# Causal attention in a macaron block: mixes divided and split in their own PSUM bank, both turns of the near probabilities in the other bank, the output added before the low part

### What does this kernel compute?

```python
q = x @ Wq + bq                      # x is the layer-normalised input
kv = x @ Wkv + bkv
k, v = jnp.split(kv, [H * DQK], axis=-1)
q = _rope(q.reshape(b, s, H, DQK).transpose(0, 2, 1, 3))      # H = 16, DQK = DV = 64
k = _rope(k.reshape(b, s, H, DQK).transpose(0, 2, 1, 3))
v = v.reshape(b, s, H, DV).transpose(0, 2, 1, 3)
scores = jnp.einsum('bhqd,bhkd->bhqk', q, k) * (1.0 / np.sqrt(DQK))
scores = jnp.where(causal[None, None], scores, -jnp.inf)
probs = jax.nn.softmax(scores, axis=-1)
out = jnp.einsum('bhqk,bhkd->bhqd', probs, v)
out = out.transpose(0, 2, 1, 3).reshape(b, s, H * DV)
return out @ Wo + bo
```

### What does the change do?

The staging tile "on" goes away: the division writes back into the mix's own bank ps_p, and the high and the low part are read from there. Both turns now go to ps_z[1], one after the other: the first directly behind the scores, the second behind the mix, after ScalarE has copied the first away. The first turn's copy alternates between the old place in probT and a spare SBUF tile (the one that "on" used). ScalarE makes the first copy before the exponentials of query tile 3, and the high part of the queries and the second copy before those of query tile 2. On VectorE the low part is moved behind the output's addition, except in slot 5, and the mix of the next pair waits until the low part is done.

```diff
--- before.py
+++ after.py
@@ -1215,7 +1215,7 @@
             copy_p(unit(B // NB - 1, NB - 1), 1)
 
 
-def attention_phase(nc, io, g, sem, x_dram, out_dram, r_dram, last_dram, x_ready, ffn_sems, next_in, xin, xres, on):
+def attention_phase(nc, io, g, sem, x_dram, out_dram, r_dram, last_dram, x_ready, ffn_sems, next_in, xin, xres, spare):
 
 
 
@@ -1339,7 +1339,7 @@
         mix_bank = pb("ps_p", [P, S])
         scores_of = lambda qt: (ps_x[:, :, 0:P], ps_m[:], ps_x[:, :, P:S], ps_w[:])[qt]
         v_bank = lambda u: ps_z[1 if u % NP == X_TURN + 2 else 0]
-        turn_bank = (ps_z[1], mix_bank)
+        near = (probT[:, 0:START[1]], spare)
         out_bank = lambda w: mix_bank if (w + OUT0) % NP == X_TURN else ps_z[1]
         raw_wo = far[:].rearrange("p m b h a c -> p (m b h a c)")[:, 0:2048].rearrange("p (c n) -> p c n", c=PAIRS)
         of_head = lambda hh: slice(hh * ADH, (hh + 1) * ADH)
@@ -1549,14 +1549,13 @@
             def divide(j, p):
                 dve.wait_ge(pv_mm.sem, pv_mm.at(j, p + 1))
                 dve.wait_ge(spread_s.sem, spread_s.at(j, 32 * (p + 1)))
-                need(dve, ohi_s, j, p)
-                by_block = lambda ap: ap.rearrange("p (t b r) -> p t b r", t=TT, r=QUAD)
-                nc.vector.tensor_tensor(by_block(on[:]), by_block(mix_bank[:]), R[:, p % 2].rearrange("p b t r -> p t b r"), ALU.mult).then_inc(on_s.sem, 1)
+                by_block = mix_bank[:].rearrange("p (t b r) -> p t b r", t=TT, r=QUAD)
+                nc.vector.tensor_tensor(by_block, by_block, R[:, p % 2].rearrange("p b t r -> p t b r"), ALU.mult).then_inc(on_s.sem, 1)
 
             def low_part(j, p):
                 dve.wait_ge(ohi_s.sem, ohi_s.at(j, p + 1))
                 at = (p // 2) % 2, p % 2
-                nc.vector.tensor_tensor(oT[1][:, at[0], at[1], :], on[:], oT[0][:, at[0], at[1], :].bitcast(F32), ALU.subtract)\
+                nc.vector.tensor_tensor(oT[1][:, at[0], at[1], :], mix_bank[:], oT[0][:, at[0], at[1], :].bitcast(F32), ALU.subtract)\
                     .then_inc(olo_s.sem, 1)
 
             def slot(t):
@@ -1572,8 +1571,6 @@
                     divide(j, p - 2)
                 if t.has(p):
                     largest(j, p, MIDDLE)
-                if t.has(p - 2):
-                    low_part(j, p - 2)
                 if t.first and p == -1:
                     first_queries()
                     output_bias()
@@ -1582,10 +1579,14 @@
                     result(j, p - OUT0)
                 if t.has(p + 1):
                     query_low(j, p + 1)
+                if p == X_TURN and t.has(p - 2):
+                    low_part(j, p - 2)
                 if turning:
                     x_low(j + 1)
                 if t.output() and not early:
                     result(j, p - OUT0)
+                if p != X_TURN and t.has(p - 2):
+                    low_part(j, p - 2)
                 if p in (X_STATS, X_STATS + 1):
                     statistics(j + 1, range(2 * (p - X_STATS), 2 * (p - X_STATS) + 2))
                 if p == X_MOMENTS:
@@ -1650,15 +1651,20 @@
                 nc.scalar.copy(v[:, ck % 2, 2 * half:2 * half + 2, :], v_bank(u)[:].rearrange("p (t n) -> p t n", t=2))\
                     .then_inc(v_s.sem, 1)
 
-            def copy_pt(j, p, k):
+            def copy_near(j, p):
+                need(act, pv_mm, j, p - 1)
+                act.wait_ge(pt_mm.sem, pt_mm.at(j, NEAR * p + 1))
+                nc.scalar.copy(near[p % 2], ps_z[1][:]).then_inc(pta_s.sem, 1)
+
+            def copy_next(j, p):
                 need(act, pv_mm, j, p)
-                act.wait_ge(pt_mm.sem, pt_mm.at(j, NEAR * p + k + 1))
-                nc.scalar.copy(probT[:, START[k]:START[k + 1]], turn_bank[k][:, 0:START[k + 1] - START[k]]).then_inc(pta_s.sem, 1)
+                act.wait_ge(pt_mm.sem, pt_mm.at(j, NEAR * p + 2))
+                nc.scalar.copy(probT[:, START[1]:START[2]], ps_z[1][:, 0:START[2] - START[1]]).then_inc(pta_s.sem, 1)
 
             def high_part(j, p):
                 act.wait_ge(on_s.sem, on_s.at(j, p + 1))
                 need(act, wo_mm, j, 2 * (p // 2) - 2)
-                nc.scalar.copy(oT[0][:, (p // 2) % 2, p % 2, :], on[:]).then_inc(ohi_s.sem, 1)
+                nc.scalar.copy(oT[0][:, (p // 2) % 2, p % 2, :], mix_bank[:]).then_inc(ohi_s.sem, 1)
 
             def slot(t):
                 j, p = t.j, t.p
@@ -1670,22 +1676,22 @@
                     high(j, p + 1, 1)
                 if turning:
                     normalise(j + 1, (2,))
+                if t.has(p - 1):
+                    copy_near(j, p - 1)
                 if t.has(p):
                     exps(j, p, 3)
-                if t.has(p - 1):
-                    copy_pt(j, p - 1, 0)
                 if turning:
                     normalise(j + 1, (3,))
+                if t.has(p + 1):
+                    high(j, p + 1, 0)
+                if t.has(p - 1):
+                    copy_next(j, p - 1)
                 if t.has(p):
                     exps(j, p, 2)
                 if t.has(p - 2):
                     high_part(j, p - 2)
-                if t.has(p + 1):
-                    high(j, p + 1, 0)
                 for u in t.values()[0:1]:
                     values(j, u)
-                if t.has(p - 1):
-                    copy_pt(j, p - 1, 1)
                 for u in t.values()[1:]:
                     values(j, u)
                 if turning and not t.last:
@@ -1731,7 +1737,7 @@
                     if t.first:
                         need(pe, z_s[1], j, u)
                     if t.first or t.p == LEAD:
-                        need(pe, pta_s, j, NEAR * (u - 4) + 1)
+                        need(pe, pta_s, j, NEAR * (u - 3))
                 w = (wq, wk)[i]
                 products(ps_z[i][:], [[part[:, ch, at * P:(at + 1) * P] for ch in range(DC)] for part in w],
                          [[part[:, ch, :] for ch in range(DC)] for part in xT]).then_inc(z_mm[i].sem, 1)
@@ -1742,7 +1748,7 @@
                     part = z_s[1 if second else 0]
                     pe.wait_ge(part.sem, part.at(t.j, u + (1 if second else 2) if t.has(u + 1) else u + 1))
                     if second:
-                        pe.wait_ge(pta_s.sem, pta_s.at(t.j, NEAR * (t.p - 1) + 1))
+                        pe.wait_ge(pta_s.sem, pta_s.at(t.j, NEAR * t.p))
                 cols = slice((ck % 4) * 2 * P, (ck % 4 + 1) * 2 * P)
                 at = slice((2 * side + half) * P, (2 * side + half + 1) * P)
                 out = products(v_bank(u)[:, half * 2 * P:(half + 1) * 2 * P], [[part[:, ch, at] for ch in range(DC)] for part in xT],
@@ -1791,11 +1797,11 @@
                     else:
                         pe.wait_ge(xo_s.sem, xo_s.at(j, p + 1 - OUT0))
                 else:
-                    need(pe, on_s, j, p)
+                    pe.wait_ge(pta_s.sem, pta_s.at(j, NEAR * p + 1))
                 at = 0
                 for hh, kb in TURNS[k]:
                     for qt in range(kb, NEAR):
-                        last = nc.tensor.transpose(turn_bank[k][:, at:at + P], prob[:, p % 2, hh, PLACE[qt]][:, kb * P:(kb + 1) * P], g.ident[:])
+                        last = nc.tensor.transpose(ps_z[1][:, at:at + P], prob[:, p % 2, hh, PLACE[qt]][:, kb * P:(kb + 1) * P], g.ident[:])
                         at += P
                 last.then_inc(pt_mm.sem, 1)
 
@@ -1804,11 +1810,13 @@
                     pe.wait_ge(xo_s.sem, xo_s.at(j, X_TURN - OUT0 + 1))
                 pe.wait_ge(pta_s.sem, pta_s.at(j, NEAR * (p + 1)))
                 pe.wait_ge(turn_s.sem, turn_s.at(j, p + 1))
+                need(pe, olo_s, j, p)
                 pe.wait_ge(v_s.sem, v_s.at(j, 2 * (p // 2) + 2))
                 values_of = lambda kb, hh: v[:, (p // 2) % 2, kb, (p % 2) * P + hh * ADH:(p % 2) * P + (hh + 1) * ADH]
                 for kb in range(NEAR):
                     for hh in range(2):
-                        nc.tensor.matmul(mix_bank[of_head(hh), kb * P:NEAR * P], values_of(kb, hh), probT[:, OFF[hh, kb]:OFF[hh, kb] + WIDTH[kb]],
+                        src, at = (probT, OFF[hh, kb]) if kb else (near[p % 2], OFF[hh, kb])
+                        nc.tensor.matmul(mix_bank[of_head(hh), kb * P:NEAR * P], values_of(kb, hh), src[:, at:at + WIDTH[kb]],
                                          start=(kb == 0), stop=(kb == NEAR - 1))
                 for qt, at in sorted(FAR.items()):
                     for kb in range(qt + 1):
@@ -1822,9 +1830,9 @@
                 if k == 0:
                     pe.wait_ge(olo_s.sem, olo_s.at(t.j, 2 * grp + 2))
                     if t.at == X_TURN:
+                        pe.wait_ge(olo_s.sem, olo_s.at(t.j, t.p - 1))
+                    elif t.has(t.p - 1):
                         pe.wait_ge(pta_s.sem, pta_s.at(t.j, NEAR * t.p))
-                    elif t.has(t.p - 1):
-                        pe.wait_ge(pta_s.sem, pta_s.at(t.j, NEAR * (t.p - 1) + 1))
                     else:
```

(6 more changed lines are left out.)

### What did one profiled run look like?

The page is one execution under the profiler, slowest core; times in us unless marked ns, Lnnn a source line. Parts: engine busy times, 40 slices in busy tenths (PEclk is TensorE's granted clock), DMA queues, the critical chain, the costliest instruction groups (busy, mean ns, idle before and its releaser), DMA issues. The chain is left out here.

```text
span 2583.0 us, 55024 instructions
## 1 busy us (share of the span) xinstructions
PE 2293.5 (89%) x17624; PEld 1777.5 (69%) x17624; DVE 1957.4 (76%) x3128; ACT 1426.3 (55%) x3741; POOL 1493.8 (58%) x1268
## 2 busy tenths in 40 slices
PE   7986899789988989899889989999998978986998
PEld 5753577577777777777777777777777765752676
DVE  6741478488888888888898898888888876741576
ACT  2321444366776766666667767766676653321343
POOL 1100444578778787787777777877777831100342
PEclk9999999899999999999999999999999999998999
DMA  7369654478878888788788788887887876469443
GB/s 248 131 247 409 216 171 131 129 211 238 224 208 227 227 230 233 209 239 230 205 234 224 212 225 222 228 229 212 234 224 212 234 195 226 151 256 408 158 148 102
DMA packets 340247, 561.56 MB, mean 217 GB/s; under 512 B 63616, under 2 KB 274176, under 8 KB 338944
## 3 DMA queue, kind: packets, MB, share of 16 engines
q1 hardware_dynamic: 339968, 558.14, 73.6%
HBM read 329.42 MB, written 161.48 MB: 190 GB/s over the span
## 5 line engine op out<-in xcount | busy, mean ns | idle before, releaser
L1439 POOL TENSOR_TENSOR att_z_sb<-att_z_sb,att_cos 128x512 f32<-128x512 f32 x255 | 360.1, 1412 | 298.3 <-DMA att_zs<-att_z_sb 298.2
L1442 POOL TENSOR_TENSOR att_z_sb<-att_z_sb,att_zs 128x512 f32<-128x512 f32 x255 | 364.7, 1430 | 20.0
L1440 POOL TENSOR_TENSOR att_zs<-att_zs,att_sin 128x512 f32<-128x512 f32 x255 | 351.8, 1379 | 0.0
L1642 ACT ACTIVATE att_far<-att_ps_w,att_nmax 128x512 f32<-128x512 f32 x256 | 173.5, 683 | 245.4 <-DVE att_nmax L1535 211.8
L1547 DVE STREAM_TRANSPOSE att_farT<-att_got 128x1792 f32<-128x1792 f32 x128 | 261.0, 2039 | 62.2 <-DMA att_got<-last_tiles_blocks 61.4
L1816 PE MATMUL att_ps_p<-att_farT,att_v_sb 128*64 128x128 f32 x3584 | 220.8, 275 | 0.0
L1513 DVE TENSOR_TENSOR att_qT_lo<-att_z_sb,att_qT_hi 128x512 fp32r<-128x512 f32 x128 | 209.7, 1638 | 3.5 <-ACT att_qT_hi L1626 3.5
L1816 PEld LDWEIGHTS att_ps_p<-att_farT,att_v_sb 128*64 128x64 f32 x3584 | 203.2, 138 | 0.0
L1447 POOL TENSOR_TENSOR att_kT_lo<-att_z_sb,att_kT_hi 128x512 fp32r<-128x512 f32 x128 | 163.5, 1277 | 33.6 <-ACT att_kT_hi L1626 33.6
L1559 DVE TENSOR_TENSOR att_oT_lo<-sh_kT,att_oT_hi 128x512 fp32r<-128x512 f32 x128 | 144.9, 1132 | 44.9 <-ACT att_oT_hi L1661 40.6
L1055 POOL TENSOR_TENSOR com_b_kblk<-sh_blkmask,sh_kT 128x128 f32<-128x128 f32 x64 | 32.3, 525 | 243.3 <-POOLq L500 195.8
(11 more groups left out here) (247 smaller groups left out, 7142.2 us busy)
## 6 DMA issues: line engine op xcount, KB each, us to landing
last_tiles_blocks<-att_far SPq DMA_DIRECT2D x128, 896.0 KB, 6.4
att_got<-last_tiles_blocks SPq DMA_DIRECT2D x512, 224.0 KB, 4.3
att_zs<-att_z_sb SPq DMA_DIRECT2D x512, 128.0 KB, 2.7
att_R<-inverse_sums SPq DMA_DIRECT2D x256, 128.0 KB, 6.0
ffn_w<-in_e_W SPq DMA_DIRECT2D x30, 1024.0 KB, 9.6
ffn_wg<-in_e_Wg SPq DMA_DIRECT2D x24, 1024.0 KB, 13.3
x_normalised_transposed<-dis_b_xnT SPq DMA_DIRECT2D x32, 512.0 KB, 3.0
ffn_w<-in_e_W SPq DMA_DIRECT2D x32, 512.0 KB, 15.6
```

What stands on the lines that cost most here:

```text
L1439: nc.gpsimd.tensor_tensor(z[:, m, i, :], z[:, m, i, :], cos[:], ALU.mult)
L1440: nc.gpsimd.tensor_tensor(zs[:, m, i, :], zs[:, m, i, :], sin[:], ALU.mult).then_inc(sin_s[i].sem, 1)
L1442: nc.gpsimd.tensor_tensor(z[:, m, i, :], z[:, m, i, :], zs[:, m, i, :], ALU.add).then_inc(sum_s[i].sem, 1)
L1642: nc.scalar.activation(dst, src, ACT.Exp, bias=nmax[:, p % 2, qt, hh:hh + 1], accum_out=sums[:, p % 2, hh, qt:qt + 1]).then_inc(exp_s.sem, 1)
```

### How long did it take before?

| | |
|---|---|
| time, median of 3 runs | 2588.14 us (2583.92 to 2588.91) |
| time of the profiled execution | 2584.82 us |
| its span | 2583.0 us |
| TensorE (PE) busy | 2293.5 us (89%) |
| VectorE (DVE) busy | 1957.4 us (76%) |
| ScalarE (ACT) busy | 1426.3 us (55%) |
| GpSimd (POOL) busy | 1493.8 us (58%) |
| DMA | 561.56 MB, mean 217 GB/s |

### What was predicted before the run?

No engine alone was taken to bound it; a loop through K projection, scores, VectorE and addition holds it. K and turn waits, 45.2 of 800 us, make 90; about half, 48 us, gives 2540 us, range 2502 to 2574.

### What happened to the run time?

Change in run time: -2.7%.

The changed kernel takes 2516.59 us (median of 4 runs, 2513.49 to 2524.26) against 2588.52 us for the kernel before (median of 4, 2583.92 to 2591.88): a ratio of 0.9728, 95% interval 0.9701 to 0.9754, or 72 us less. The profiled execution was the slowest of the four, 2524.26 us; its span is 2521.5 us, 61.5 us shorter than before.

The account below looks back on a forecast made before the run.

Parts of the forecast that it names:

- The low part leaves the loop: Loop K projection, wide scores, VectorE's work, addition, K projection: placing the mix's low part behind the addition removes 1.12 us on average.
- a move that the forecast named only as a burden: ScalarE's fixed chain: first copy before wide exponentials, second before the next ones, ahead of the value copy the Q projection awaits.
- The operand in PSUM makes the low part 0.44 us shorter: On VectorE, a subtraction with one PSUM operand took 681 ns against 1125 ns; load falls about 0.44 us a step.
- The second turn's wait for the division, 7.7 us in 800: On TensorE, the second turn no longer waits for the division, a wait of 7.7 us in 800.
- Half of 90 us is given back: All K and turn waits gone would be 90 us over the attention; about half counted, 0.37 us a step, 48 us.
- A shorter step makes the far tiles' wait grow: Far tiles' second loop, through the DMA: their transpose waited 28.7 us in 800 for its load; a shorter step lengthens that.

### Why was the forecast right in sign and mechanism, and too small?

The forecast was 2540 us, 48 us less, within 2502 to 2574; measured were 2516.59 us, 72 us less.

**Main cause: VectorE's chain between the score maxima and the output addition became shorter, and TensorE's K projection waits for that addition.** On average the addition starts 6.53 us after the wide mask, before 8.71 (slots 0 to 4 and 7). Before, TensorE stood idle 37.5 us in 800 for it; after, not at all. The step from mask to mask fell by 0.67 to 1.19 us in five of the eight slots of a sequence. It did not fall in slot 6 (11.61 to 11.66 us), whose addition stood ahead of the query low part in both kernels: the K projection behind it had waited only 1.0 of the 77 us that this wait took in the whole attention.

The parts of the change were timed in other combinations. "Low part" and "query low part" are VectorE's two subtractions, mean ns; the addition is the mean time after the mask, and the wait is the K projection's for it, 800 to 1600 us; beside the other kernels the kernel before took 2587.05 to 2589.48 us:

| kernel | time, us | low part | query low part | addition, us | wait, us |
|---|---|---|---|---|---|
| before | 2588.52 | 1125 | 1660 | 8.71 | 37.5 |
| changed, but staging in SBUF and the low part ahead of the addition | 2603.75 | 1166 | 1700 | 8.85 | 66.8 |
| changed, but the low part ahead of the addition | 2540.89 | 691 | 1091 | 7.53 | 13.7 |
| changed, but staging in SBUF | 2542.88 | 1284 | 1087 | 6.54 | 0 |
| changed | 2516.59 | 678 | 995 | 6.53 | 0 |
| before, with the low part behind the addition | 2570.84 | 1296 | 1114 | 7.41 | 1.0 |
| the same, with ScalarE's query high part sooner | 2548.33 | 1180 | 1050 | 6.78 | 0 |

The last row is the kernel before with only two moves, and it has 41 us of gain, over half. With the new turns and banks added (staging still in SBUF) it is the fourth row; the intervals of the two ratios overlap (0.9818 to 0.9855, 0.98 to 0.9844), so nothing is shown for the banks as such. With the mix read from PSUM besides, it is the changed kernel: another 26 us. In part these may be a wait of TensorE for the low part in slot 5 that the fourth kernel kept without need; slot 5 alone makes 14 of them.

**What the forecast missed: the query low part, which no edit touches, fell too, and by more than the low part did.** Its time goes by what GpSimd is doing. In the kernel before, in all of the 122 steps of 128 in which a tensor_tensor of GpSimd was under way when it started, it ended 0.53 to 0.57 us after that instruction; in the other six it took 0.68 to 0.69 us. In the changed kernel it ended 0.54 to 0.66 us after it in all of 92 such steps, and took 0.68 us in the 36 others. The low part, read from SBUF, waits in the same way in nearly every step, and GpSimd is held up in turn: in 118 of the 122 steps its instruction had begun while the low part ran, and took 1.54 to 1.82 us instead of 1.29. So the low part held up GpSimd, and the query low part, directly behind it, then waited nearly the whole of that instruction. One such step of the kernel before, then one of the changed kernel:

```profile
1040.41 0.89 DVE L1559 TENSOR_TENSOR att_oT_lo<-sh_kT,att_oT_hi 128x512 fp32r<-128x512 f32 x1
1040.84 1.62 POOL L1442 TENSOR_TENSOR att_z_sb<-att_z_sb,att_zs 128x512 f32<-128x512 f32 x1
1041.23 1.77 DVE L1513 TENSOR_TENSOR att_qT_lo<-att_z_sb,att_qT_hi 128x512 fp32r<-128x512 f32 x1
```

```profile
1029.49 1.29 POOL L1439 TENSOR_TENSOR att_z_sb<-att_z_sb,att_cos 128x512 f32<-128x512 f32 x1 [1.27 <-DMA att_zs<-att_z_sb]
1030.44 0.89 DVE L1513 TENSOR_TENSOR att_qT_lo<-att_z_sb,att_qT_hi 128x512 fp32r<-128x512 f32 x1
```

With an operand in PSUM the low part took 674 to 684 ns in the changed kernel (800 to 1600 us), whatever GpSimd did. Put back ahead of the query low part, but still read from PSUM, it held up none of the GpSimd instructions that the query low part met: all took 1.32 us or less. Moving the low part away does as much, as the table shows: wherever either was done the query low part took 995 to 1114 ns on average, and where neither was done 1660 to 1700.

Point by point:

- *The low part leaves the loop.* Right, but not the only way to the gain, and better together with a move that the forecast named only as a burden. With the low part ahead of the addition again, 48 of the 72 us stayed. The order alone on the old kernel gave 16 us, since VectorE then waited 40.2 us in 800 for ScalarE's high part of the queries; with that made ahead of the second exponentials the wait was 0.2 us and the gain 41 us. The forecast took ScalarE's new order for a cost.
- *The operand in PSUM makes the low part 0.44 us shorter.* Right: 1125 to 678 ns. With the 0.67 us of the query low part this is 1.1 us a step of VectorE's time, more than twice the term in the forecast's sum.
- *The two parts do not add.* With the new turns kept, the order alone brought 61 us (2603.75 to 2542.88), the PSUM operand alone 63 us (to 2540.89), both 87 us and not 124. Either takes the 0.6 us off the query low part, which can go only once, and then other things end the step.
- *The second turn's wait for the division, 7.7 us in 800.* It went, but short waits for ScalarE's copies came (15.8 us in 800 together). The new turns, copies and banks alone made the kernel slower, 2603.75 us: ScalarE's high part of the mix came later, and the addition with it. They pay by making room to keep the mix in its bank, and they carry ScalarE's sooner query high part (16 us of gain without it, 41 with it, on the kernel before with the low part moved).
- *Half of 90 us is given back.* The forecast took TensorE's waits for the addition and for the division as 90 us over the attention, and let half return as waits in the far tiles' path through the DMA and behind ScalarE's copies. As a statement on TensorE's idle time that was near: it fell by 51.3 us from the first mask to the last (159.5 to 108.2), and its waits ahead of the mix, which needs the turned far tiles and ScalarE's copies, grew from 2.9 to 22.8 us in 800. Put at nothing, without a reason, was TensorE's busy time, which fell there by 13.5 us (1457.5 to 1444.0) for as many matmuls. These two make the 64.8 us by which that stretch shrank; the stretches on either side grew by 3.3 us, and the medians lie 72 us apart where the profiled spans lie 61.5.
- *A shorter step makes the far tiles' wait grow.* Right: VectorE's wait for their load grew from 28.7 to 108.7 us in 800. Most of that filled time that VectorE had been freed of (50.3 us less busy in 800) and that it had lost to scores and to ScalarE (32.7 and 18.4 us before, 12.8 and none after). Slots 0 and 1 of each sequence, where that wait is longest (51.9 and 41.1 of 211 us in the attention), stayed at 12.87 and 12.48 us, although their K projections no longer wait for the addition. With the far tiles' loads moved ahead in the queue those two slots grew to 15.04 and 14.72 us, so that transfers are on the path there in that kernel; that they also bound the changed kernel there is likely by its waits, but not shown by a run.

Left open: why TensorE was busy 13.5 us less in the attention. The K projection's first two products, which no longer start behind a wait, took 401 ns each instead of 438, which is 9.3 us, but the ends of matmuls are modelled in the profile, and other groups of matmuls moved up and down too, some by more. No run isolates it.

### What carries over to other kernels?

Follow the loop from the engine that waits, through the in-order queue of the engine it waits for, back to itself, and ask of each instruction on it whether the waiter needs it: a low part that nobody needs before the next step stood 1.1 us in front of an addition that TensorE needed at once. When one engine's order is changed, look at what will then come last for it; the same move was worth 16 us without and 41 us with its partner on ScalarE. An instruction of VectorE with both operands in SBUF took 0.68 to 1.8 us here, by where GpSimd stood: look at its shortest and its longest time and at what runs just ahead of it, since two of them in a row took 1125 and 1660 ns and apart 1180 and 1050, and reading one operand of the first from PSUM made the second shorter too.
